# An adaLN transformer block on eight cores: the output projection of fourteen heads written as three fp32r products

## The chip, the cores and the metric

The kernel runs on all 8 cores of one Trainium2 chip. Each core computes 128 of the 1,024 token rows: the batch has 4 sequences of 256 tokens, and two cores share a sequence. There is no exchange between cores; each loads all the weights itself. The metric is the device time in microseconds (us) of the slowest core, as the median of several runs.

## The reference, cut to what matters

All inputs are float32; D = 512, 32 heads of 128, so INNER = 4096. The attention half of the block:

```
h    = layernorm(x) * (1 + ca) + sa
q, k = rms_norm(h @ Wq + bq, gq), rms_norm(h @ Wk + bk, gk)     # the norm runs over all 4096 columns
v    = h @ Wv + bv
attn = softmax(q k^T / sqrt(128))                                # 32 heads, 256 keys
out  = attn @ v                                                  # heads side by side: 4096 columns
x    = x + ga * (out @ Wo + bo)                                  # the output projection
```

Then a second layernorm, a 512 x 512 feed-forward product with eight low-rank additions, its gate gb, and a second residual. The modulation vectors sa, ca, ga, sb, cb, gb come from a small matrix, and ga and gb are kept at 0.25 or more in size.

## The kernel before, in words

The engines' programs are written out by hand, one in-order list per engine, and meet through semaphores; nothing reorders them. The first half of the time builds q^T and k^T for all heads. The second half is one loop over the heads, n = 0 to 31, called **steps** here.

In step n TensorE does, in this order: `transposes(n+1)` (the probabilities of head n+1, L856), `scores(n+3)` (L845), `values(n+6)` (six fp32r products of 128x512 that make the next piece of v, L819, up to n = 25), `weigh(n)` (probabilities times v, L866, into the one PSUM bank `o_bank`), and `project(n-1)` (head n-1's output times its 128 rows of Wo, L874, accumulated in `sum_bank`). In step 6 and step 12 a gate sum (L890) follows, in step 25 the columns of the second modulation (L898).

ScalarE in step n: `copy_pT(n+1)` (L395), `hi_wv(n+8)` (the fp32r high part of a piece of Wv, L346), `exp(n+3)` (L389), in every fourth step (n = 1, 5, 9, ... 25) `copy_v` (L384), and `copy_o(n)` (L401), which moves head n's output with its bias from `o_bank` to `oT`.

VectorE in step n: `maxima(n+3)` (row maxima of the scores, L589 and L592), `lo_wv(n+7)` (the fp32r low part of Wv, L538), in the steps n = 1, 5, 9, ... 25 `copy_v` (L603), `normalise(n+3)` (L597, L599), and extra work in some steps: `weigh_mod2` (L608, L611) in steps 2-5, 8-11, 14-17 and 20-23; `gate_sign` (L618, L620) and `gate_size` (L626) in steps 7 and 13; gating of the feed-forward weights and the like (L632 to L649) in steps 18, 19, 24 and 25; `modulation2` (L668) in step 26; `gate_wo` (L654) on the last three heads' Wo, then `gate_earlier` (L658) and `attention_part` (L663), from step 28 on.

The waits that matter here: `weigh(n)` overwrites `o_bank`, so it waits until `copy_o(n-1)` has read it (`o_ready`). `exp` waits for `maxima`, `normalise` for `exp`. Only the SP queue loads Wo: `load_wo(n)` (L240) waits until `project(n-4)` has freed its buffer, so the Wo rows of head 31 are asked for when `project(27)` is done. Heads 0 to 28 go to `sum_bank`; `gate_earlier` reads it when the 29 are summed, and on VectorE it stands behind `gate_wo(31)`. `attention_part` and TensorE's `add_part` (L904) follow, then the last projection, the second layernorm and the feed-forward product.

A value is split in two fp32r parts by writing it once as fp32r (high) and once as the value less the high part (low), and a product is then high x high + low x high + high x low. That is how the kernel before makes k and v; q, the scores, the weighing and the projection are fp32 products.

Of the kernel before, what the change touches and what calls it, by code (L numbers as in the profile page):

```python
# [6 lines left out]
F32 = mybir.dt.float32  # L7
F32R = mybir.dt.float32r
# [46 lines left out]
GB_STEP = MOD_STEP[3] + KT  # L55
MOD2_STEP = GB_STEP + 1
GATED_WO = H - 3
STREAM_ORDER = [(j, p) for p in range(PAIRS - 1) for j in "qk"] + [("k", PAIRS - 1), ("q", PAIRS - 1)]
SLOT = {item: i % RAW for i, item in enumerate(STREAM_ORDER)}
BY_HEAD = (("k", 0), ("k", 1))  # L60
# [9 lines left out]
def adaln_block(nc, x, c_col, wmod_early, wmod_late, wk, wq, wv, wo, vecs, rows, w_ffn, lora_a_t, lora_b_t, lora_w, out):  # L70
    ctx = ExitStack()
    with ctx:
# [3 lines left out]
        def sem(name):  # L76
# [14 lines left out]
        early = sb("early", [P, 4 * D])  # L91
        work = sb("work", [P, 8 * S])
        oT = sb("oT", [P, 2, OWN])
        rk = sb("rk", [P, S])
        ident = sb("ident", [P, P])
        ones = sb("ones", [P, P])
# [79 lines left out]
        diag_ready, rk_mm, rk_ready = sem("diag_ready"), sem("rk_mm"), sem("rk_ready")  # L176
        wv_hi, wv_lo, v_mm, v_copied, v_copied_dve = (
            sem("wv_hi"), sem("wv_lo"), sem("v_mm"), sem("v_copied"), sem("v_copied_dve"))
        wo_mm = sem("wo_mm")
        s_mm, max_done, negmax_done, exp_done, inv_done, prob_ready = (  # L180
            sem("s_mm"), sem("max_done"), sem("negmax_done"), sem("exp_done"), sem("inv_done"), sem("prob_ready"))
        t_mm, pT_copied, pv_mm, o_ready = sem("t_mm"), sem("pT_copied"), sem("pv_mm"), sem("o_ready")
# [114 lines left out]
        def _(act):  # L297
# [94 lines left out]
            def copy_pT(n):  # L392
# [2 lines left out]
                nc.scalar.activation(pT[n % 2], t_bank[n % 2][:, 0:S].rearrange("p (k q) -> p k q", k=TT),  # L395
                                     ACT.Copy).then_inc(pT_copied, 1)

            def copy_o(n):
                act.wait_ge(pv_mm, n + 1)
                after(act, wo_mm, n - 1)  # L400
                nc.scalar.activation(oT[:, n % 2], o_place(n), ACT.Identity,  # L401
                                     bias=vec[:, VEC_BV, n:n + 1]).then_inc(o_ready, 1)

            copy_v(0)
# [7 lines left out]
            for n in range(H):  # L412
                if n + 1 < H:
                    copy_pT(n + 1)
                if n + WV_SLOTS < CHUNKS:
                    hi_wv(n + WV_SLOTS)
                if n + AHEAD < H:
                    exp(n + AHEAD)
                if (n + LEAD) % KT == KT - 1 and n + LEAD < CHUNKS:
                    copy_v((n + LEAD) // KT)  # L420
                copy_o(n)

            nc.scalar.activation(table[:, 3:4], ones[:, 0:1], ACT.Sqrt)
# [16 lines left out]
        def _(dve):  # L440
# [160 lines left out]
            def copy_v(g):  # L601
                dve.wait_ge(v_mm, KT * (g + 1))
                nc.vector.tensor_copy(v[:, g, 1], v_bank[1][:, :]).then_inc(v_copied_dve, 1)  # L603

            def weigh_mod2(m, k):
                if k == 0:
                    dve.wait_ge(mod2_in, 16 * (m + 1))
                    ins = nc.vector.tensor_scalar(mod_acc[:, m], mod_w2[:, 0], silu[:, 2, 0:1], None, ALU.mult)  # L608
                else:
                    dve.wait_ge(mod2_weighed, KT * m + k)  # L610
                    ins = nc.vector.scalar_tensor_tensor(out=mod_acc[:, m], in0=mod_w2[:, k], scalar=silu[:, 2, k:k + 1],  # L611
                                                         in1=mod_acc[:, m], op0=ALU.mult, op1=ALU.add)
                ins.then_inc(mod2_weighed, 1)
# [64 lines left out]
            for n in range(H):  # L678
                if n + AHEAD < H:
                    maxima(n + AHEAD)  # L680
                if n + LEAD + 1 < CHUNKS:
                    lo_wv(n + LEAD + 1)
                for m in (L_GA, L_GB):
                    if n == GATE_STEP[m] + 1:
                        gate_sign(m)
                if (n + LEAD) % KT == KT - 1 and n + LEAD < CHUNKS:
                    copy_v((n + LEAD) // KT)
                if n + AHEAD < H:
                    normalise(n + AHEAD)
                for m in range(4):  # L690
                    if MOD_STEP[m] <= n < MOD_STEP[m] + KT:
                        weigh_mod2(m, n - MOD_STEP[m])
                for m in (L_GA, L_GB):
                    if n == GATE_STEP[m] + 1:
                        gate_size(m)
                if n == X_BO_STEP:
                    gate_bo()
                    gate_ffn(0)
                if n == X_BO_STEP + 1:
                    add_x()  # L700
                    gate_ffn(1)
                if n == GB_STEP:
                    gate_bias()
                    gate_ffn(2)
                if n == GB_STEP + 1:
                    gate_ffn(3)
                    gate_lora()
                if n == MOD2_STEP + 1:
                    modulation2()
                if GATED_WO <= n + 1 < H:  # L710
                    gate_wo(n + 1)
                if n == GATED_WO + 1:
                    gate_earlier()
# [29 lines left out]
        def _(pe):  # L743
# [115 lines left out]
            def weigh(n):  # L859
# [2 lines left out]
                pe.wait_ge(v_copied_dve, n // HPG + 1)  # L862
                if n + 1 < H:
                    after(pe, o_ready, n)
                for k in range(TT):
                    last = mm(o_place(n), v[:, n // HPG, k, n % HPG * HD:(n % HPG + 1) * HD],  # L866
                              pT[n % 2][:, k, :], start=k == 0, stop=k == TT - 1)
                last.then_inc(pv_mm, 1)

            def project(n):  # L870
                pe.wait_ge(o_ready, n + 1)
                if n < GATED_WO:
                    pe.wait_ge(wo_in[n % WO_RAW], 16 * (n // WO_RAW + 1))
                    mm(sum_bank[:, :], oT[:, n % 2], wo_raw[:, n % WO_RAW], start=n == 0, stop=n == GATED_WO - 1).then_inc(wo_mm, 1)  # L874
                    return
# [164 lines left out]
```

## Time and profile before

| | |
|---|---|
| runs before | 225.62, 225.89, 227.37 us; median 225.89 us |
| profiled execution | 225.09 us; span of its slowest core 223.3 us |
| spans of the 8 cores | 220.8 to 223.3 us |
| busy, share of the span | TensorE 97%, VectorE 66%, ScalarE 50% |
| mean granted TensorE clock | 0.992 on cores 0, 4 and 7, 1.000 on the others |
| the loop over heads (steps 1 to 31) | from 110.06 us to about 209 us |
| one plain step | 3.34 to 3.35 us |

The span is counted from the first to the last instruction of the slowest core; the profiled execution's own time is 1.8 us longer than its span. Busy time of TensorE comes from modelled ends, so starts of instructions are the safer reading: the time between two starts on one engine is what the first of them cost. All the times below are of core 0, the slowest.

### The profile page before, as it was taken

What the parts mean: (1) busy time and instruction counts of PE and PEld (TensorE: products, weight loads), DVE (VectorE), ACT (ScalarE), POOL (GpSimd) and SP (SyncE); (2) the same over time, 40 slices, a digit from 0 to 9 for tenths busy, and PEclk for the clock granted to TensorE, in tenths of its full rate; (3) what the DMA queues carried; (4) which work ended last, traced back from release to release, by engine and by line L of the source; (5) the groups of instructions that cost most, each with busy time, mean ns of one, the idle gap of its engine ahead of it and who ended that gap; (6) DMA issues with size and microseconds to landing.
All of it is one profiled execution on the core that took longest, in us unless ns stands there. A gap on an engine that the chain in (4) does not pass through costs nothing.

```text
span 223.3 us, 3998 instructions; the slowest of 8 cores (220.8 to 223.3 us)
## 1 busy us (share of the span) xinstructions
PE 216.2 (97%) x1366; PEld 185.5 (83%) x1366; DVE 146.7 (66%) x384; ACT 110.6 (50%) x253; POOL 0.9 (0%) x8
## 2 busy tenths in 40 slices
PE   6999999999999999999999999999999999989985
PEld 6999899999999999987877767776777777766865
DVE  2325866785787669834667757875868876755551
ACT  5022544544554354543666655665656665525420
POOL 1000000000000000000000000000000000000000
PEclk9999999999999999988999999999999999999999
DMA  5988979999986891096135689849747822313001
GB/s 106 325 286 301 320 243 264 303 241 278 349 262 222 283 309 77 1 270 200 50 94 164 144 270 369 244 147 359 151 105 193 307 62 83 94 50 121 21 0 47
DMA packets 17011, 43.07 MB, mean 193 GB/s; under 512 B 2144, under 2 KB 2656, under 8 KB 16352
## 3 DMA queue, kind: packets, MB, share of 16 engines
q1 hardware_dynamic: 16704, 42.30, 62.1%
q10 hardware_dynamic: 288, 0.52, 1.0%
q8 instruction: 11, 0.18, 0.4%
q14 instruction: 8, 0.07, 0.1%
HBM read 42.55 MB, written 0.26 MB: 192 GB/s over the span
## 4 chain that ended last, share of the span: by engine, by line
PE 83%; DMA 6%; DVE 4%; SPq 3%; issue 1%; ACT 1%; DVEq 0%; ACTq 0%
PE bank L819 20%; PE bank L761 19%; PE bank L756 11%; PE bank L874 10%; PE bank L845 6%; DMA lora_col<-lora_w 6%; PE bank L866 6%; PE bank L856 3%; PE bank L969 2%; SPq L227 1%; PE bank L909 1%; PE bank L890 1%; SPq L211 1%; PE bank L898 1%; DVE work L589 1%
## 5 line engine op out<-in xcount | busy, mean ns | idle before, releaser
L819 PE MATMUL bank<-w_hi,hcat 128*128 128x512 f32 x128 | 46.2, 442 | 0.3 <-DVE v L603 0.3
L761 PE MATMUL bank<-hcat,w_hi 128*128 128x256 f32 x240 | 44.8, 287 | 0.5 <-DVE w_lo L496 0.5
L761 PEld LDWEIGHTS bank<-hcat,w_hi 128*128 128x128 f32 x240 | 37.2, 191 | 0.7 <-issue 0.7
L761 PE MATMUL bank<-hcat,w_lo 128*128 128x256 f32 x120 | 33.9, 283 | 0.0
L756 PE MATMUL bank<-h,w_raw 128*128 128x128 f32 x256 | 31.2, 275 | 0.0
L756 PEld LDWEIGHTS bank<-h,w_raw 128*128 128x128 f32 x256 | 30.1, 192 | 0.1
L874 PE MATMUL bank<-wo_raw,oT 128*128 128x512 f32 x58 | 29.7, 594 | 0.0
L819 PEld LDWEIGHTS bank<-w_hi,hcat 128*128 128x128 f32 x128 | 24.4, 193 | 5.3 <-DVE v L603 0.7
L589 DVE CUSTOM_DVE_ANT_0 work<-bank,rk 128x256 f32<-128x256 f32 x32 | 13.6, 424 | 20.0 <-PE bank L845 17.2
L819 PE MATMUL bank<-w_lo,hcat 128*128 128x512 f32 x64 | 25.9, 405 | 0.0
L395 ACT ACTIVATE work<-bank 128x256 f32<-128x256 f32 x32 | 12.3, 383 | 26.0 <-PE bank L856 26.0
L389 ACT ACTIVATE work<-work,negmax,rms 128x256 f32<-128x256 f32 x32 | 19.2, 600 | 9.2 <-DVE negmax L592 9.0
L310 ACT ACTIVATE w_hi<-w_raw 128x1024 fp32r<-128x1024 f32 x14 | 14.8, 1057 | 17.1 <-issue 17.1
L761 PEld LDWEIGHTS bank<-hcat,w_lo 128*128 128x128 f32 x120 | 22.9, 191 | 0.0
L856 PEld LDWEIGHTS bank<-ident,work 128*128 128x128 f32 x64 | 8.7, 143 | 16.7 <-issue 11.5
L538 DVE TENSOR_TENSOR w_lo<-wv_raw,w_hi 128x512 fp32r<-128x512 f32 x32 | 21.8, 684 | 0.4 <-ACT w_hi L346 0.4
L866 PEld LDWEIGHTS bank<-work,v 128*128 128x128 f32 x128 | 19.0, 190 | 2.9 <-issue 0.6
L491 DVE TENSOR_TENSOR w_lo<-w_raw,w_hi 128x1024 fp32r<-128x1024 f32 x14 | 17.1, 1222 | 5.9 <-ACT w_hi L310 5.9
L866 PE MATMUL bank<-work,v 128*128 128x128 f32 x128 | 19.5, 275 | 0.2 <-ACT oT L401 0.2
L346 ACT ACTIVATE w_hi<-wv_raw 128x512 fp32r<-128x512 f32 x32 | 19.6, 623 | 0.0
L845 PE MATMUL bank<-kT,qT 128*128 128x256 f32 x64 | 18.9, 380 | 0.0
L337 ACT ACTIVATE work<-kT 128x512 f32<-128x512 f32 x15 | 9.4, 625 | 14.8 <-DVE kT L514 14.8
(132 smaller groups left out, 274.6 us busy)
## 6 DMA issues: line engine op xcount, KB each, us to landing
w_raw<-wq SPq DMA_DIRECT2D x16, 512.0 KB, 6.3
wv_raw<-wv SPq DMA_DIRECT2D x32, 256.0 KB, 6.9
wo_raw<-wo SPq DMA_DIRECT2D x32, 256.0 KB, 4.0
w_raw<-wk SPq DMA_DIRECT2D x14, 512.0 KB, 7.1
w_raw<-wmod_late SPq DMA_DIRECT2D x4, 1024.0 KB, 7.4
wv_raw<-wmod_early SPq DMA_DIRECT2D x4, 512.0 KB, 8.7
w_raw<-wk SPq DMA_DIRECT2D x4, 256.0 KB, 13.2
w_raw<-w_ffn SPq DMA_DIRECT2D x1, 1024.0 KB, 9.7
```

What stands on the lines that cost most here:

```text
L346: nc.scalar.activation(hi_chunk[:, c % WV_SLOTS], raw_chunk[:, c % WV_SLOTS], ACT.Copy).then_inc(wv_hi, 1)
L389: nc.scalar.activation(prob[n % PROBS], scaled[n % 2], ACT.Exp, scale=rms[:, 4, 0:1], bias=negmax[:, n % 2:n % 2 + 1], accum_out=rowsum[:, ...
L491: nc.vector.tensor_tensor(lo_pair[:, p % SPLIT], raw_pair[:, SLOT["k", p]], hi_pair[:, p % SPLIT].bitcast(F32), ALU.subtract).then_inc(w_l ...
L538: nc.vector.tensor_tensor(lo_chunk[:, s], raw_chunk[:, s], hi_chunk[:, s].bitcast(F32), ALU.subtract).then_inc(wv_lo, 1)
L589: nc.vector.tensor_tensor_reduce(scaled[i], s_bank[i][:, 0:S], rk[:, :], 1.0, LOWEST, ALU.mult, ALU.max, rowmax[:, i:i + 1]).then_inc(max_ ...
L756: return mm(q_place(n), raw_pair[:, SLOT["q", n // 2], n % 2, k, :], h[:, k, 0:OWN], start=k == 0, stop=k == KT - 1)
L761: last = mm(k_place(n), lhs[:, s, n % 2, k, :], hcat[:, k, rhs], start=k == 0 and i == 0, stop=k == KT - 1 and i == 2)
L819: last = mm(v_bank[t][:, :], hcat[:, k, lhs], rhs[:, s], start=k == 0 and i == 0, stop=k == KT - 1 and i == 2)
L845: mm(s_bank[n % 2][:, 0:S], qT[:, n], kT[:, n], start=True, stop=True).then_inc(s_mm, 1)
L856: last = nc.tensor.transpose(t_bank[n % 2][:, k * P:(k + 1) * P], prob[n % PROBS][:, k * P:(k + 1) * P], ident[:])
L866: last = mm(o_place(n), v[:, n // HPG, k, n % HPG * HD:(n % HPG + 1) * HD], pT[n % 2][:, k, :], start=k == 0, stop=k == TT - 1)
L874: mm(sum_bank[:, :], oT[:, n % 2], wo_raw[:, n % WO_RAW], start=n == 0, stop=n == GATED_WO - 1).then_inc(wo_mm, 1)
```

## The change: what it does

`SPLIT_WO` holds the odd heads 1, 3, ... 27, fourteen of them. For such a head n:

- ScalarE writes `wo_hi` (Wo rows as fp32r, 128x512) in `hi_wo(n)`, just ahead of `copy_o(n)`, and `copy_o(n)` writes its output as fp32r into `oT_hi`. `hi_wo(n)` waits for the load of Wo.
- VectorE writes `wo_lo` (128x512) in `lo_wo(n)`, behind `normalise(n+3)` of step n, and `oT_lo` (128x128, read from `o_bank` with the bias added) in `lo_o(n)`, in step n+1 behind `maxima(n+4)`.
- TensorE's `project(n)` becomes three fp32r products of 128x512 in place of one fp32 product, and waits for `wo_lo` and `oT_lo`. `weigh(n+1)` waits for `lo_o(n)` too, as that still reads `o_bank`.

Even heads, and heads 29 to 31, stay as they were. There is one buffer of each new tile.

```
+SPLIT_WO = set(range(1, GATED_WO, 2))
...
+            def hi_wo(n):
+                act.wait_ge(wo_in[n % WO_RAW], 16 * (n // WO_RAW + 1))
+                after(act, wo_mm, n - 1)
+                nc.scalar.activation(wo_hi[:, :], wo_raw[:, n % WO_RAW], ACT.Copy).then_inc(wo_hi_done, 1)
+
             def copy_o(n):
                 act.wait_ge(pv_mm, n + 1)
                 after(act, wo_mm, n - 1)
-                nc.scalar.activation(oT[:, n % 2], o_place(n), ACT.Identity,
+                nc.scalar.activation(oT_hi[:, :] if n in SPLIT_WO else oT[:, n % 2], o_place(n), ACT.Identity,
                                      bias=vec[:, VEC_BV, n:n + 1]).then_inc(o_ready, 1)
...
+                if n in SPLIT_WO:
+                    hi_wo(n)
                 copy_o(n)
...
+            def lo_wo(n):
+                dve.wait_ge(wo_hi_done, n // 2 + 1)
+                nc.vector.tensor_tensor(wo_lo[:, :], wo_raw[:, n % WO_RAW], wo_hi[:, :].bitcast(F32), ALU.subtract).then_inc(wo_lo_done, 1)
+
+            def lo_o(n):
+                dve.wait_ge(o_ready, n + 1)
+                nc.vector.scalar_tensor_tensor(out=oT_lo[:, :], in0=o_place(n), scalar=vec[:, VEC_BV, n:n + 1],
+                                               in1=oT_hi[:, :].bitcast(F32), op0=ALU.add, op1=ALU.subtract).then_inc(o_lo_done, 1)
...
                 if n + AHEAD < H:
                     maxima(n + AHEAD)
+                if n - 1 in SPLIT_WO:
+                    lo_o(n - 1)
                 if n + LEAD + 1 < CHUNKS:
                     lo_wv(n + LEAD + 1)
...
                 if n + AHEAD < H:
                     normalise(n + AHEAD)
+                if n in SPLIT_WO:
+                    lo_wo(n)
...
                 if n + 1 < H:
                     after(pe, o_ready, n)
+                if n - 1 in SPLIT_WO:
+                    pe.wait_ge(o_lo_done, n // 2)
...
             def project(n):
                 pe.wait_ge(o_ready, n + 1)
+                if n in SPLIT_WO:
+                    pe.wait_ge(wo_lo_done, n // 2 + 1)
+                    pe.wait_ge(o_lo_done, n // 2 + 1)
+                    for lhs, rhs in ((oT_hi, wo_hi), (oT_lo, wo_hi), (oT_hi, wo_lo)):
+                        last = mm(sum_bank[:, :], lhs[:, :], rhs[:, :], start=False, stop=False)
+                    last.then_inc(wo_mm, 1)
+                    return
```

Line numbers of the changed kernel differ from those of the profile, as lines were added. Three places show where the new work stands.

VectorE before, end of step 5 and start of step 6. L603 is `copy_v`, L597 and L599 `normalise`, L611 `weigh_mod2`, the two L589 and L592 `maxima`, L538 `lo_wv`.

```order
L603 COPY v<-bank 128x512
L597 RECIPROCAL rowinv<-rowsum 128x1
L599 TENSOR_SCALAR work<-work,rowinv 128x256
L611 SCALAR_TENSOR_TENSOR early<-w_raw,silu,early 128x512
L589 ISA work,rowmax<-bank,rk 128x256
L589 ISA rowmax 128x1
L592 TENSOR_TENSOR negmax<-rowmax,rms 128x1
L538 TENSOR_TENSOR w_lo<-wv_raw,w_hi 128x512
```

The same place in the changed kernel; L619 is `lo_wo(5)`, L623 `lo_o(5)`, the others are the same in order.

```order
L615 COPY v<-bank 128x512
L609 RECIPROCAL rowinv<-rowsum 128x1
L611 TENSOR_SCALAR work<-work,rowinv 128x256
L619 TENSOR_TENSOR wo_lo<-wo_raw,wo_hi 128x512
L632 SCALAR_TENSOR_TENSOR early<-w_raw,silu,early 128x512
L601 ISA work,rowmax<-bank,rk 128x256
L601 ISA rowmax 128x1
L604 TENSOR_TENSOR negmax<-rowmax,rms 128x1
L623 SCALAR_TENSOR_TENSOR oT_lo<-bank,vec,oT_hi 128x128
L550 TENSOR_TENSOR w_lo<-wv_raw,w_hi 128x512
```

`lo_wo` came in ahead of `weigh_mod2` and of the next step's `maxima`, and `lo_o` between `maxima` and `lo_wv`.

ScalarE in the changed kernel, steps 27 and 28: `copy_pT(28)`, `exp(30)`, `hi_wo(27)` (L406), `copy_o(27)`, `copy_pT(29)`, `exp(31)`.

```order
L400 ACTIVATE work<-bank 128x256
L394 ACTIVATE work,rowsum<-work,negmax,rms 128x256
L406 ACTIVATE wo_hi<-wo_raw 128x512
L411 ACTIVATE oT_hi<-bank,vec 128x128
L400 ACTIVATE work<-bank 128x256
L394 ACTIVATE work,rowsum<-work,negmax,rms 128x256
```

`hi_wo(27)` stands where `copy_o(27)` began before, behind `exp(30)`.

TensorE in the changed kernel, from `weigh(27)` to `transposes(30)`: L893 is `weigh`, L908 the fp32 `project(26)`, L881 `transposes`, L870 `scores(31)`, the three L903 `project(27)`.

```order
L893 MATMUL bank<-work,v 128x128 x2
L908 MATMUL bank<-wo_raw,oT 128x512
L881 MATMUL bank<-ident,work 128x128 x2
L870 MATMUL bank<-kT,qT 128x256
L893 MATMUL bank<-work,v 128x128 x2
L903 MATMUL bank<-wo_hi,oT_hi 128x512
L903 MATMUL bank<-wo_hi,oT_lo 128x512
L903 MATMUL bank<-wo_lo,oT_hi 128x512
L881 MATMUL bank<-ident,work 128x128 x2
```

One L908 of head 27 has become three L903; in this stretch no `values` stand between `scores` and `weigh`.

## Rows read from the trace of the kernel before

**Rows 1.** The page's chain that ended last: shares of the span by engine

```profile
PE 83%; DMA 6%; DVE 4%; SPq 3%; issue 1%; ACT 1%; DVEq 0%; ACTq 0%
```

**Rows 2.** Timeline, TensorE in steps 3 and 4 (start us, us, engine, line, operation)

```profile
116.97 0.60 PE L845 MATMUL bank<-kT,qT 128*128 128x256 f32 x2
...
117.87 0.40 PE L819 MATMUL bank<-w_lo,hcat 128*128 128x512 f32 x1
...
118.80 0.60 PE L866 MATMUL bank<-work,v 128*128 128x128 f32 x4
...
119.24 1.02 PE L874 MATMUL bank<-wo_raw,oT 128*128 128x512 f32 x2
...
120.10 0.38 PE L856 MATMUL bank<-ident,work 128*128 128x128 f32 x2
```

**Rows 3.** Timeline: one ScalarE high part, one VectorE subtraction reading PSUM

```profile
127.49 0.62 ACT L346 ACTIVATE w_hi<-wv_raw 128x512 fp32r<-128x512 f32 x1
...
221.06 0.29 DVE L740 TENSOR_TENSOR wv_raw<-bank,row_bc 128x128 f32<-128x128 f32 x1 [0.64 <-PE bank L988]
```

**Rows 4.** Timeline, ScalarE and VectorE from step 5 to `weigh(6)`; last: `maxima` in step 4

```profile
126.18 0.36 ACT L401 ACTIVATE oT<-bank,vec 128x128 f32<-128x128 f32 x1
...
126.49 0.35 DVE L599 TENSOR_SCALAR work<-work,rowinv 128x256 f32<-128x256 f32 x1
...
126.75 0.74 DVE L611 SCALAR_TENSOR_TENSOR early<-w_raw,silu,early 128x512 f32<-128x512 f32 x1
...
127.64 0.42 DVE L589 CUSTOM_DVE_ANT_0 work<-bank,rk 128x256 f32<-128x256 f32 x1
...
128.19 0.69 DVE L538 TENSOR_TENSOR w_lo<-wv_raw,w_hi 128x512 fp32r<-128x512 f32 x1
...
128.84 0.60 PE L866 MATMUL bank<-work,v 128*128 128x128 f32 x4
...
120.95 0.42 DVE L589 CUSTOM_DVE_ANT_0 work<-bank,rk 128x256 f32<-128x256 f32 x1 [0.75 <-PE bank L845]
```

**Rows 5.** Timeline, steps 7 to 8, 13 to 14, and VectorE at step 20

```profile
134.78 0.69 DVE L626 SCALAR_TENSOR_TENSOR h<-early,h 128x512 f32<-128x512 f32 x1
...
136.61 0.61 PE L866 MATMUL bank<-work,v 128*128 128x128 f32 x4
...
156.52 0.68 DVE L626 SCALAR_TENSOR_TENSOR h<-early,h 128x512 f32<-128x512 f32 x1
...
157.12 0.42 DVE L589 CUSTOM_DVE_ANT_0 work<-bank,rk 128x256 f32<-128x256 f32 x1
...
157.76 0.60 PE L866 MATMUL bank<-work,v 128*128 128x128 f32 x4
...
176.65 0.42 DVE L589 CUSTOM_DVE_ANT_0 work<-bank,rk 128x256 f32<-128x256 f32 x1 [0.20 <-PE bank L845]
```

**Rows 6.** Timeline, steps 26 to 30, all engines

```profile
198.46 0.42 DVE L589 CUSTOM_DVE_ANT_0 work<-bank,rk 128x256 f32<-128x256 f32 x1 [1.17 <-PE bank L845]
...
200.69 0.41 PE L856 MATMUL bank<-ident,work 128*128 128x128 f32 x2 [0.96 <-DVE mod L668]
...
202.83 0.35 ACT L401 ACTIVATE oT<-bank,vec 128x128 f32<-128x128 f32 x1
...
203.32 0.68 PE L866 MATMUL bank<-work,v 128*128 128x128 f32 x4
...
203.84 1.02 PE L874 MATMUL bank<-wo_raw,oT 128*128 128x512 f32 x2
...
204.90 0.33 SPq L240 DMA_DIRECT2D wo_raw<-wo  x1
...
207.76 0.69 DVE L654 TENSOR_TENSOR wo_raw<-wo_raw,h 128x512 f32<-128x512 f32 x1 [1.09 <-DMA wo_raw<-wo]
```

**Rows 7.** DMA issues: Wo of head 9, issued at 130.3 (count, KB, us to landing)

```profile
wo_raw<-wo SPq DMA_DIRECT2D x1, 256.0 KB, 10.2
```

**Rows 8.** Windows ahead of the loop (PE, PEld, DVE, ACT, POOL busy, PEclk, DMA, GB/s)

```profile
100.00:104.00 4.00, 4.00 (x17) 3.33 (x16) 1.68 (x7) 1.75 (x4) 0.00 (x0) 0.75 0.99 296
```

More of the change, by code:

```diff
@@ L93, in adaln_block @@
         oT = sb("oT", [P, 2, OWN])
+        oT_hi = sb("oT_hi", [P, OWN], F32R)
+        oT_lo = sb("oT_lo", [P, OWN], F32R)
+        wo_hi = sb("wo_hi", [P, D], F32R)
+        wo_lo = sb("wo_lo", [P, D], F32R)
         rk = sb("rk", [P, S])
@@ L178, in adaln_block @@
             sem("wv_hi"), sem("wv_lo"), sem("v_mm"), sem("v_copied"), sem("v_copied_dve"))
-        wo_mm = sem("wo_mm")
+        wo_mm, wo_hi_done, wo_lo_done, o_lo_done = sem("wo_mm"), sem("wo_hi_done"), sem("wo_lo_done"), sem("o_lo_done")
         s_mm, max_done, negmax_done, exp_done, inv_done, prob_ready = (
```

## The prediction, as it was made before the result

> **What bounds the kernel now.** I read the chain that ended last first: TensorE holds 83% of it, VectorE 4% [rows 1]. So what TensorE does in the loop over heads is paid in full, and the other engines cost something only where TensorE waits for them. Next I read TensorE's timeline of a plain step [rows 2]: the starts of scores, values, weigh, project and the next transposes follow one another without an idle note, so a shorter `project` shortens the step. Then I read VectorE in the steps where it has extra work [rows 4, 5], because the change puts two operations per odd head there, and one of them now stands in front of `weigh`. Last the end of the loop [rows 6], where TensorE no longer has `values` to do while it waits.
>
> **TensorE's gain.** The fp32 product costs 120.10 - 119.24 = 0.86 us. The last four fp32r products of 512 columns before `weigh` take 118.80 - 117.87 = 0.93, 0.23 each [rows 2], so three cost 0.70. Entering fp32r from fp32 costs nothing visible: from scores (half of an 0.86 product, 0.43) to the third fp32r product are 0.90 us, which is 0.43 + 2 x 0.23. The gain is 0.16 per odd head. Bounds: starts are given to 0.01, so a product may be 0.22 and the gain 0.20; if the three lose 0.16 or more between fp32 neighbours, it is 0. The row of 0.23 is the same operation and shape, so I take it. Heads 1 to 23, projected in steps 2 to 24, give 12 x 0.16 = -1.9 us (0 to -2.4); heads 25 and 27 are counted at the end.
>
> **New work beside.** `hi_wo` is the operation of L346 on the same shape, 0.62 us [rows 3]; `lo_wo` is that of L538, 0.69 [rows 4], and since back-to-back VectorE operations overlap a little (a 0.68 us one starts the next 0.60 later, 157.12 - 156.52 [rows 5]) it pushes what follows by 0.60. `lo_o` is not in the trace. Below it lies the 128x128 subtraction reading PSUM, 0.29 [rows 3], above it the 128x256 `maxima`, 0.42 [rows 4]. It has a per-partition scalar as well, and at 512 columns that operation takes 0.74 (L611) against 0.69 [rows 4]; so 0.29 + 0.06 = 0.35. The Trainium skill (VectorE: DVE Perf Modes, The TRN2 errata) gives (N+151)/0.96 for a two-tensor fp32 operation, 0.29 us at N = 128 as an estimate, which says that a 128-column operation is mostly fixed cost. By it the sum below would be about 0.5 us lower.
>
> **The deadline on VectorE.** In an even step, `weigh` now waits for `lo_o`, which stands behind `maxima`. In step 6 `maxima` starts at 127.64, the next operation 0.55 later, so `lo_o` would end at 127.64 + 0.55 + 0.35 = 128.54. TensorE restarts 0.14 after the operation it waits for (copy_o ends 202.83 + 0.35 = 203.18, weigh starts 203.32 [rows 6]), so 128.68 against 128.84 [rows 4]. VectorE may be about 0.16 us late; beyond that TensorE waits, and a `weigh` restarted from a wait takes 0.08 more (203.84 - 203.32 = 0.52 [rows 6] against 119.24 - 118.80 = 0.44 [rows 2]). How late VectorE is depends on the odd step before it, which now also holds `lo_wo`:
>
> - Plain odd steps and those with `weigh_mod2` alone (before steps 2, 4, 12, 16, 24): VectorE idles 0.75 before the next `maxima` [rows 4], `lo_wo` takes 0.60 of that. No wait.
> - Odd steps with `copy_v` and `weigh_mod2` (before steps 6, 10, 18, 22): L611 at 126.75 runs up to the next `maxima` at 127.64. ScalarE begins `hi_wo` where `copy_o` began, 126.18, and ends at 126.80; `lo_wo` 126.82; L611 127.42; free 0.68 later, 128.10: 0.46 late. TensorE waits 0.46 - 0.16 + 0.08 = 0.38. Four of them: 1.5.
> - Step 7, with the gate: L626 at 134.78 moves to 135.38, `maxima` to 135.98, `lo_o` ends at 136.88, weigh 137.02 for 136.61 [rows 5], with the 0.08 a wait of 0.49.
> - Step 13, gate and `copy_v`: L626 156.52 to 157.12, `maxima` 157.12 to 157.72, `lo_o` ends 158.62, weigh 158.76 for 157.76: 1.08.
> - Step 19: VectorE idles only 0.20 before the next `maxima` [rows 5], so it is 0.40 late and step 20 waits 0.32.
>
> Together 3.4 us of waits in seven even steps, in place of the 0.16 that each step gains. ScalarE has room for `hi_wo` there: its next work, `copy_pT`, waits for TensorE's transposes of the next step.
>
> **The end of the loop.** Step 26: `lo_o(25)` ends at 198.46 + 0.55 + 0.35 = 199.36, weigh restarts at 199.50, and project ends at 199.50 + 0.52 + 0.70 = 200.72. TensorE waited until 200.69 anyway, for `modulation2` (0.96 idle) [rows 6]; cost about 0, and no gain for head 25. Step 27: `hi_wo(27)` takes the place of `copy_o(27)` at 202.83 and ends at 203.45; `lo_wo` 203.47; `maxima(31)` 204.07; `lo_o(27)` ends 204.97; `weigh(28)` 205.11 in place of 203.32: 1.79 late. With the project's 0.16 the signal that head 27 is done comes 1.63 late. On it hangs the load of head 31's Wo (issued 204.90), for which `gate_wo(31)` waits (207.76, 1.09 idle, ended by the DMA) [rows 6]; behind that in VectorE's order stand `gate_earlier` and `attention_part`, and then the whole tail. So +1.6.
>
> **Sum.** -1.9 + 3.4 + 1.6 + 0 = +3.1 us on the profiled execution's 225.09, that is 228.2. The median of the three runs, 225.89, lies 0.8 above that execution; on the median the forecast is **229.0**. Bounds of the gain (+1.9, -0.5) and of `lo_o` (eight places at +0.07 or -0.06, about +-0.5) carry the sum from +2.1 to +5.5, so 228.0 to 231.4 on the median; both upper ends together are unlikely.
>
> **Rivals.**
>
> - VectorE keeps up (the other side, not slower). It decides at 0.16 us of lateness: if `lo_wo` pushes what follows by some 0.35 or less, steps 6, 10, 18, 20 and 22 don't wait. Then the loop gains 1.9 and the end loses some 0.6 for `hi_wo` alone: 225.89 - 1.3 = 224.6, no change by the bound. For it: VectorE is 4% of the chain [rows 1]. Against it: the same operation takes 0.69 [rows 4], and those steps have no idle time in front of `maxima`. Chance 0.10.
> - Half of the waits: either the load for head 31 is not what sets the end, or the waits in the middle overlap with time TensorE already lost. It gives +1.4, 227.3. Against the first: the 1.09 idle before L654 [rows 6]. Chance 0.18.
> - The clock. Just ahead of the loop, in 100 to 104 us, the granted clock's mean is 0.75 [rows 8], so half of those 4 us ran at 1.2 GHz. The wait at step 28 is the longest new one. If 2 us or twice that were again run at half speed, 1 to 2 us of work are lost: 230.5. Against it: no fall at the 0.96 us wait of step 27. Chance 0.07.
> - The change doesn't give the products for less: each switch between fp32 and fp32r exposes something that the long run of six in `values` hides. The gain is 0 and the sum +5: 230.9. Chance 0.07.
> - The products cost much less: they run at the pace of their weight loads and not of their columns, as cheap as the four 128-column products of `weigh`, 0.44 / 4 = 0.11 [rows 2]. Then a head gains 0.86 - 0.33 = 0.53, the twelve 6.4, the end loses 1.8 - 0.5 = 1.3, and the sum is -1.7: 224.2. Against it: 0.23 in each `values` [rows 2]. Chance 0.02. The Trainium skill (TensorE: Matmul & The Clock Gate, Back-to-back issue gap) has such a rule: some 131 ns for 512 columns in a stream of weight loads and products. The trace disagrees, with 0.23.
> - A smaller matter inside the forecast: `hi_wo` needs Wo about a step earlier than the projection did. Head 9's load took 10.2 us [rows 7] and would land at about 140.5, when ScalarE comes to it; if it lands later, step 10 waits so much more.
>
> **Numbers.** The forecast's case, +2.1 to +4.5, has 0.56. About 1%, 2.3 us, is what a measurement of this kernel can tell from no change. Slower by over 1%: forecast, clock and the useless products, 0.56 + 0.07 + 0.07, less what the forecast's low bound leaves within 1%: 0.68. Within 1%: the half, VectorE keeping up, and that edge: 0.27. Faster by over 1%: 0.05, for a gain at its upper bound with no waits. The range reaches down to the half of the waits less 0.7 for a cheaper `lo_o` and gain (226.6) and up past the useless products (231.0); it leaves out VectorE keeping up, the cheap products and the double upper end, under 2 in 10.
>
> **What would show it.** Three products of `project` at 0.23 each between weigh and transposes; in steps 6, 8, 10, 14, 18, 20 and 22 an idle TensorE ahead of weigh, released by `lo_o`, about 0.4 each and 1.0 in step 14, and none in steps 2, 4, 12, 16, 24; VectorE without idle time before those `maxima`; `weigh(28)` 1.8 late, and the load of head 31's Wo and everything after it late by 1.6. I am wrong if `lo_o` ends before `values` do in those steps, if the end of the loop finds another cover, or if the three products take more or less than 0.70.

## The result and the profile after

| | before | after |
|---|---|---|
| median of six runs, us | 225.72 (224.50 to 227.37) | 230.47 (229.73 to 231.31) |
| ratio, 95% interval | 1 | 1.0211 (1.0181 to 1.0241) |
| profiled execution, us | 225.09 | 231.31 |
| spans of the 8 cores, us | 220.8 to 223.3 | 225.0 to 229.5 |

The change makes the kernel 2.1% slower, some 4.8 us. Executions in which the cores of one die ran at a lower clock throughout are left out of every time and ratio here. The page of the changed kernel, of its slowest core (5), gives busy time, share of the span and instructions, and then the chain that ended last:

```profile
PE 218.9 (95%) x1380; PEld 189.7 (83%) x1380; DVE 157.4 (69%) x412; ACT 117.9 (51%) x267; POOL 0.9 (0%) x8
...
PE 65%; DVE 14%; DMA 10%; issue 5%; SPq 3%; ACT 1%; DVEq 0%
```

VectorE is busy for 69% of the span, little more than the 66% of before, yet it holds 14% of the chain where it held 4% [rows 1]. The cores differ more than before, in span and in clock:

```profile
core: us from the first to the last instruction, mean granted TensorE clock
...
core 2: 226.1 us, clock 1.000
...
core 4: 225.0 us, clock 1.000
core 5: 229.5 us, clock 0.978
```

Of the 4.5 us between the spans of cores 4 and 5, 2.4 lie ahead of the loop: step 1 begins at 108.75 on core 4 and at 111.15 on core 5. Over all profiles of this case it begins anywhere from 107.7 to 111.9 (before: 107.8 to 110.1). What sets this scatter is not shown here; the terms below leave it out, as they count from the start of step 1.

Core 4 lost neither clock nor time on a late load in the loop, so the terms of the sum are read there. First its TensorE in step 2, the plain case (start us, us, engine, line, operation; L893 is `weigh`, L903 the three products, L881 `transposes`):

```profile
114.13 0.61 PE L893 MATMUL bank<-work,v 128*128 128x128 f32 x4
114.49 0.47 PE L903 MATMUL bank<-wo_hi,oT_hi 128*128 128x512 f32 x1
114.80 0.39 PE L903 MATMUL bank<-wo_hi,oT_lo 128*128 128x512 f32 x1
115.03 0.39 PE L903 MATMUL bank<-wo_lo,oT_hi 128*128 128x512 f32 x1
115.26 0.38 PE L881 MATMUL bank<-ident,work 128*128 128x128 f32 x2
```

From `weigh` to `transposes` are 1.13 us; before, they were 120.10 - 118.80 = 1.30 [rows 2]. The second and the third product cost 0.23 each, `weigh` and the first together 0.67. The gain is 0.17. Busy times are modelled: a product of 0.39 is followed 0.23 later, 0.16 ahead of its noted end, so an idle note shows some 0.16 less than the delay. Next, step 13 to 14 of the same core, VectorE and the `weigh` that waits for it, and behind that all of core 4's waits of TensorE for `lo_o` from 109 to 206 us (us in total, times, longest; the view counts waits over 0.15):

```profile
155.44 0.69 DVE L619 TENSOR_TENSOR wo_lo<-wo_raw,wo_hi 128x512 fp32r<-128x512 f32 x1
156.04 0.69 DVE L647 SCALAR_TENSOR_TENSOR h<-early,h 128x512 f32<-128x512 f32 x1
...
156.65 0.42 DVE L601 CUSTOM_DVE_ANT_0 work<-bank,rk 128x256 f32<-128x256 f32 x1
...
157.18 0.34 DVE L623 SCALAR_TENSOR_TENSOR oT_lo<-bank,vec,oT_hi 128x128 fp32r<-128x128 f32 x1
...
157.67 0.68 PE L893 MATMUL bank<-work,v 128*128 128x128 f32 x4 [0.83 <-DVE oT_lo L623]
...
PE bank L893 <- DVE oT_lo L623: 4.2, 7, 1.6
```

`lo_wo`, `gate_size`, `maxima` and `lo_o` stand back to back, with no idle note, and TensorE starts 0.15 after `lo_o` ends. `lo_wo` pushes what follows by 156.04 - 155.44 = 0.60. The seven waits counted are those of steps 6, 8, 10, 14, 18, 26 and 28; steps 20 and 22 have one of 0.08 and 0.14 each. The table is worked out from the starts of `transposes`, one per step, after less before on the same core; the forecast's numbers are its gains and waits netted.

| step | forecast, us | core 4 | the other cores |
|---|---|---|---|
| 2, 4, 12, 16, 24 | -0.16 each | -0.16 to -0.19 | -0.14 to -0.19 |
| 6, 18, 22 | +0.22 each | +0.21 to +0.22 | the same |
| 8 | +0.33 | +0.31 | +0.31 to +0.32 |
| 10 | +0.22 | +0.21 | +0.11 to +1.17 |
| 14 | +0.92 | +0.91 | the same |
| 20 | +0.16 | +0.13 | +0.12 to +0.14 |
| 26 | 0 | 0.0 | 0.0 on core 2, +0.87 to +1.08 on six |
| 27 | 0 | 0.0 | 0.0 on core 2, +0.23 to +1.85 on six |
| 28 | +1.63 | +1.63 | +1.12 to +1.63 |
| 29 | 0 | -0.43 | the same |
| steps 1 to 29 | +3.1 | +2.55 | core 2 +3.57, six +4.06 to +4.96 |
| behind the loop | in the 1.63 | +0.63 | +0.22 to +0.44 |

Two places answer for what the forecast lacks. TensorE of core 4 at the end of the loop (L932 is `modulation2`'s sixteen one-column products, L870 `scores`), with VectorE's and SP's part in the load of Wo(31):

```profile
195.91 1.84 PE L932 MATMUL bank<-ones,early 128*128 128x1 f32 x16
197.61 0.42 PE L881 MATMUL bank<-ident,work 128*128 128x128 f32 x2
197.87 0.60 PE L870 MATMUL bank<-kT,qT 128*128 128x256 f32 x2
199.54 0.68 PE L893 MATMUL bank<-work,v 128*128 128x128 f32 x4 [1.07 <-DVE oT_lo L623]
...
200.76 0.38 PE L881 MATMUL bank<-ident,work 128*128 128x128 f32 x2
...
205.16 0.68 PE L893 MATMUL bank<-work,v 128*128 128x128 f32 x4 [1.63 <-DVE oT_lo L623]
...
206.57 0.33 SPq L245 DMA_DIRECT2D wo_raw<-wo  x1
...
209.42 0.69 DVE L675 TENSOR_TENSOR wo_raw<-wo_raw,h 128x512 f32<-128x512 f32 x1 [2.15 <-DMA wo_raw<-wo]
```

The wait for `modulation2`, 0.96 ahead of `transposes` in step 27 [rows 6], is gone; a wait of 1.07 ahead of `weigh(26)` has taken its place, and `transposes` come no later for it. The same stretch on core 5, and under it the granted clock there (windows of 2 us; the column after the five engines' busy times):

```profile
200.25 0.60 PE L870 MATMUL bank<-kT,qT 128*128 128x256 f32 x2
201.92 1.20 PE L893 MATMUL bank<-work,v 128*128 128x128 f32 x4 [1.07 <-DVE oT_lo L623]
...
203.34 0.63 PE L903 MATMUL bank<-wo_hi,oT_lo 128*128 128x512 f32 x1
203.77 0.63 PE L903 MATMUL bank<-wo_lo,oT_hi 128*128 128x512 f32 x1
204.19 0.63 PE L881 MATMUL bank<-ident,work 128*128 128x128 f32 x2
...
200.00:202.00 2.00, 0.93 (x7) 0.56 (x6) 1.09 (x5) 0.83 (x2) 0.00 (x0) 0.82 0.25 90
202.00:204.00 2.00, 2.00 (x7) 1.80 (x8) 0.66 (x4) 0.62 (x3) 0.00 (x0) 0.50 0.00 0
204.00:206.00 2.00, 2.00 (x8) 1.62 (x7) 0.29 (x1) 0.39 (x1) 0.00 (x0) 0.50 0.24 35
```

The wait is the same 1.07, but the work behind it runs at 1.2 GHz: a product takes 0.43 in place of 0.23. Six of the eight cores show this, and only there are steps 26 and 27 longer. Core 5, the slowest, has the longest such stretch and loses 4.96 - 2.55 = 2.4 us by it; the five others, with the excess of their step 10 taken off, lose 1.3 to 1.6. The second place is step 10, where core 2 lost 1.17, and other runs up to 3.6.

### The profile page after: what moved, and what is told of

Read it like the earlier page. It is cut to its first block, busy times and chain, and to the rows that moved or that the text cites. A ratio compares the mean times of both kernels' runs of the same rounds, so it can differ in the third digit from the quotient of the medians.

```text
span 229.5 us, 4081 instructions; the slowest of 8 cores (225.0 to 229.5 us)
## 1 busy us (share of the span) xinstructions
PE 218.9 (95%) x1380; PEld 189.7 (83%) x1380; DVE 157.4 (69%) x412; ACT 117.9 (51%) x267; POOL 0.9 (0%) x8
## 4 chain that ended last, share of the span: by engine, by line
PE 65%; DVE 14%; DMA 10%; issue 5%; SPq 3%; ACT 1%; DVEq 0%
PE bank L786 15%; PE bank L844 14%; PE bank L781 9%; DMA lora_col<-lora_w 6%; PE bank L893 6%; PE bank L870 5%; PE bank L903 5%; PE bank L908 3%; DMA w_raw<-wk 3%; PE bank L881 2%; DVE work L601 2%; DVE v L615 2%; PE bank L1003 2%; DVE early L632 1%; PE bank L943 1%
## 5 line engine op out<-in xcount | busy, mean ns | idle before, releaser
L893 PEld LDWEIGHTS bank<-work,v 128*128 128x128 f32 x128 | 19.2, 199 | 9.3 <-issue 7.4
L893 PE MATMUL bank<-work,v 128*128 128x128 f32 x128 | 21.1, 289 | 3.9 <-DVE oT_lo L623 3.7
L400 ACT ACTIVATE work<-bank 128x256 f32<-128x256 f32 x32 | 12.3, 385 | 21.7 <-PE bank L881 21.1
L870 PE MATMUL bank<-kT,qT 128*128 128x256 f32 x64 | 19.4, 388 | 0.0
L881 PEld LDWEIGHTS bank<-ident,work 128*128 128x128 f32 x64 | 9.1, 147 | 11.6 <-issue 8.7
L908 PE MATMUL bank<-wo_raw,oT 128*128 128x512 f32 x30 | 16.2, 625 | 0.0
```

The source lines that it names most:

```text
L870: mm(s_bank[n % 2][:, 0:S], qT[:, n], kT[:, n], start=True, stop=True).then_inc(s_mm, 1)
```

## The experiments

Theory A: the forecast's waits of VectorE are +2.5 us in the loop and up to 0.6 behind it, and the rest of the 4.8 comes from two things that strike some cores only, the half clock behind the wait of step 26 and loads that come late for step 10 (at first held to be head 9's Wo alone). Rival B: the rest is a broad cost of the new work (memory, semaphores, products). Rival C: the half clock belongs to the load on the engine or to the length of a wait, not to this place. Ratios are against runs of the kernel before on the same chip. "Loop" is steps 1 to 29 and "tail" all that is behind them, core by core, against the same core in the profile of before.

### Heads 25 and 27 left out

```
-SPLIT_WO = set(range(1, GATED_WO, 2))
+SPLIT_WO = set(range(1, 24, 2))
```

> The same change without heads 25 and 27, so that the loop's last six steps are as before. If the waits of weigh on VectorE in the middle are worth what the trace of the change shows (+0.21 in steps 6, 18, 22, +0.31 in step 8, +0.9 in step 14, +0.13 in step 20, -0.17 in the others) and the rest of the loss lies in steps 25 to 30, the time is 1.4 us above before, about 227.1, and no core has a half-clock stretch in steps 26 to 28. Rival, the loss is spread over the kernel (weights that arrive later, ScalarE's and VectorE's added work): it stays near +4, 229.5.

Steps 2 to 24 were as after, steps 25 to 30 differed from before by nothing, and no core lost clock there. On the two cores where step 10 was not late (+0.09 and +0.11) the loop was +1.32 and +1.29, so the middle of the loop is worth that much. Two times, 229.94 and 227.89 us, are too few for a ratio. Step 10 cost +0.09 to +3.60 by core, and the slowest core, 7, was the one with 3.60. So in this profile (229.94) a single step on a single core kept the time close to that of the whole change.

### Head 27 alone left out

```
+SPLIT_WO = set(range(1, 26, 2))
```

> Heads 1 to 25 split, head 27 not. The theory that the clock falls after the wait of weigh(26) on lo_o(25): the cores that have the half-clock stretch in the change have it here too, in steps 26 and 27, and the time is 1.4 plus 1 to 1.5, about 228.4. Rival, the fall belongs to the wait in step 28 (head 27): no such stretch, since the wait at step 26 is covered by the wait for modulation2, and 227.1 as without both heads.

229.68 us, 1.0165 (1.0112 to 1.0217). TensorE's `weigh(26)` on cores 0 and 1:

```profile
202.19 0.68 PE L893 MATMUL bank<-work,v 128*128 128x128 f32 x4 [1.07 <-DVE oT_lo L623]
...
201.95 1.19 PE L893 MATMUL bank<-work,v 128*128 128x128 f32 x4 [1.07 <-DVE oT_lo L623]
```

All cores wait 1.07; on cores 1 and 6 the clock falls, on the other six not, and where it does not, step 26 costs nothing. The forecast's zero for step 26 was right as long as the clock held.

### Head 25 alone left out

```
+SPLIT_WO = set(range(1, 24, 2)) | {27}
```

The counts that the waits ask for follow the shorter list, here and below.

> Heads 1 to 23 and 27 split, head 25 not. By the theory that the wait of step 26 lets the clock fall: no half-clock stretch in steps 26 and 27; weigh(28) 1.8 late as before, so 1.4 + 1.6 = 3.0 above before, 228.7. Rival, the wait of step 28 does it: the stretch is still there, behind step 28, and the time is 230.

230.26 us, 1.021 (1.010 to 1.032). No core lost clock in steps 26 to 28. TensorE of core 4 (L933 the one-column products, L882 `transposes`, L894 `weigh`):

```profile
194.95 1.84 PE L933 MATMUL bank<-ones,early 128*128 128x1 f32 x16
...
199.77 0.41 PE L882 MATMUL bank<-ident,work 128*128 128x128 f32 x2 [0.96 <-DVE mod L690]
...
204.19 0.68 PE L894 MATMUL bank<-work,v 128*128 128x128 f32 x4 [1.63 <-DVE oT_lo L624]
```

Step 28's wait of 1.63 is longer than the 1.07 and the clock holds, which speaks against rival C's length of a wait there. The time stayed up all the same, within a wide interval, as on core 1, the slowest, the load of head 9 was late. There, the DMA issue of Wo(9) (count, KB, us to landing), ScalarE's `hi_wo(9)` and TensorE's `weigh(10)` with the granted clock behind it:

```profile
wo_raw<-wo SPq DMA_DIRECT2D x1, 256.0 KB, 12.3
...
141.13 0.63 ACT L407 ACTIVATE wo_hi<-wo_raw 128x512 fp32r<-128x512 f32 x1 [1.45 <-DMA wo_raw<-wo]
...
144.09 1.19 PE L894 MATMUL bank<-work,v 128*128 128x128 f32 x4 [2.21 <-DVE oT_lo L624]
...
144.00:146.00 2.00, 1.91 (x7) 1.75 (x8) 1.63 (x4) 0.78 (x3) 0.00 (x0) 0.50 0.65 250
```

A load that took 12.3 us held ScalarE, VectorE and TensorE in turn, and TensorE, idle for 2.21, came back at half clock: step 10 +3.32. (With heads 25 and 27 left out, the core of +3.60 also came back at half clock, from a wait of 2.46; from waits up to 1.58 in step 10 no core did.)

### Other loads out of the way of head 9's Wo

On SP's queue the feed-forward weights (1024 KB) were issued in step 4 and the low-rank factors (2 x 256 KB) in step 5, just ahead of Wo(9).

```
-                if n == HPG:
+                if n == 2 * HPG:
                     sp.dma_start(ffn, w_ffn).then_inc(ffn_in, 16)
-                if n == HPG + 1:
+                if n == 3 * HPG + 2:
                     sp.dma_start(lora_a, lora_a_t).then_inc(lora_in, 16)
```

> The change as it is, but the loads of the feed-forward weights and of the two low-rank matrices are asked for in steps 8 and 14 of the SP queue's list instead of 4 and 5, so that they no longer stand ahead of head 9's Wo. If the extra loss in step 10 (0.1 to 3.6 us by core) is ScalarE waiting for that load: step 10 is +0.21 on every core like steps 6, 18 and 22, and the time falls by 0.5 to 2 against the change, to about 229. Rival, the loss in step 10 belongs to VectorE's copy_v and weigh_mod2 alone, or to the load of the modulation weights: it stays, 230.5.

Wo(9)'s load on core 1, and `hi_wo(9)` there, now without a wait:

```profile
wo_raw<-wo SPq DMA_DIRECT2D x1, 256.0 KB, 5.9
...
140.50 0.62 ACT L406 ACTIVATE wo_hi<-wo_raw 128x512 fp32r<-128x512 f32 x1
```

Step 10 cost +0.09 to +0.22 on all eight cores, as forecast for the wait alone, so its excess came from loads that the moved ones had held up. Head 9's Wo is not the only one: between the feed-forward weights and the low-rank factors, SP also issues the modulation weights (1024 KB) for which VectorE's `weigh_mod2(8)` waits, ahead of step 9's work. The experiment frees both, so its stated rival, the modulation weights, is not ruled out by it. The traces tell them apart. Core 2 of the changed kernel (step 10 +1.17): `weigh_mod2(8)`, `hi_wo(9)` and `weigh(10)`, and under them `weigh_mod2(8)` on the same core before:

```profile
138.71 0.49 DVE L629 TENSOR_SCALAR early<-w_raw,silu 128x512 f32<-128x512 f32 x1 [1.99 <-DMA w_raw<-wmod_late]
...
140.85 0.62 ACT L406 ACTIVATE wo_hi<-wo_raw 128x512 fp32r<-128x512 f32 x1
...
143.79 0.68 PE L893 MATMUL bank<-work,v 128*128 128x128 f32 x4 [1.10 <-DVE oT_lo L623]
...
138.24 0.49 DVE L608 TENSOR_SCALAR early<-w_raw,silu 128x512 f32<-128x512 f32 x1 [2.19 <-DMA w_raw<-wmod_late]
```

Wo(9) was there when ScalarE came to it; only VectorE's wait of 1.99 stands ahead of the late `lo_o(9)`. Before, a wait of 2.19 cost core 2 some 0.1. In the four profiles with `lo_o` and `lo_wo` in the change's places and the loads not moved, step 10 cost 0.4 or more on 18 cores: on all 18 VectorE had stood for the modulation weights (0.37 to 3.17), on 12 ScalarE then also waited for Wo(9) (0.19 to 1.45); the worst, +3.60 and +3.32, had both. The Trainium skill (DMA: Bandwidth & Descriptors, Issuing engines are not separate DMA queues) says that transfers end up on the same 16 DMA engines and interleave there; 12.3 and 5.9 us for the same 256 KB agree with that. The time was 230.52 us, 1.0198 (1.0144 to 1.0253): six cores again lost clock at step 26. With either mishap alone in it the time was thus near that of the whole change; for the late loads alone (head 25 left out) the interval is too wide to say more.

### Both taken out

Head 25 left out and the loads moved, the two edits above together.

> Both accidents taken out of the change: head 25 stays fp32 (no long wait ahead of weigh(26)) and the two sets of loads that cross the load of head 9's Wo are issued four and nine steps later. If the forecast's waits are the rest, each core's loop is longer by 1.5 net up to step 25 (even steps 2, 4, 12, 16, 24 at -0.17; 6, 8, 10, 14, 18, 20, 22 at +0.1 to +0.9), 0 in step 26, +1.6 in step 28, -0.43 in step 29, together +2.5, with some +0.3 in the tail: ratio 1.011 to 1.014. Rival: the half-clock stretch comes at the wait of step 28 in its place, or the moved loads cost what they save: 1.018 to 1.022 as with the whole change.

228.88 us, 1.0113 (1.0074 to 1.0151). The loop was +2.47 to +2.60 on all eight cores and no core lost clock in it; the tail was +0.05 to +1.57 by core, with a load of Wo(31) of 2.35 to 3.71. The ratio is 0.0113 x 225.8 = 2.6 us (1.7 to 3.4). This is theory A's first half measured by itself; the even loop leaves rival B nothing there. The other 4.8 - 2.6, about 2 us with some 1 us to either side, are put down to the two mishaps. How they share it this does not tell, as with either one left in the time was about the same. The moved loads are not quite proved neutral, as the next run shows.

### The loads moved in the kernel before

> The kernel before with the two sets of loads moved and nothing else: a control for the rearranged version. Nothing in the kernel before waits for Wo in the middle of the loop, so 1.000 (0.997 to 1.003). Rival: the moved loads are themselves worth part of the rearranged version's gain: 0.995 or less.

225.43 us, 0.9976 (0.9950 to 1.0002). The loop was the same within 0.04 on six cores and 0.11 shorter on cores 2 and 3, in step 10. No difference can be told, though half a per cent of gain is not excluded.

### The two VectorE operations, one at a time

`lo_wo` left out; the third product takes `wo_hi`, so the low part of Wo is not in the sum:

```
-                if n in SPLIT_WO:
-                    lo_wo(n)
...
-                    for lhs, rhs in ((oT_hi, wo_hi), (oT_lo, wo_hi), (oT_hi, wo_lo)):
+                    for lhs, rhs in ((oT_hi, wo_hi), (oT_lo, wo_hi), (oT_hi, wo_hi)):
```

> lo_wo is left out (the third product takes wo_hi in its place), the rest of the change stays, lo_o behind maxima. If lo_wo's 0.6 us on VectorE is what makes lo_o late: steps 6, 18, 20 and 22 become -0.17, step 8 too, step 14 falls from +0.91 to about +0.35, step 28 from +1.62 to +1.09; step 26 keeps its wait, and the half-clock stretch there with it on some cores; about 1.5 to 2.5 us under the change. Rival, lo_o's own place and length suffice for the wait: steps 6, 18 and 22 stay above 0.

227.95 us, 1.0065 (1.0018 to 1.0111). Steps 6, 18, 20 and 22 went to -0.14 to -0.20, step 14 from +0.91 to +0.31, step 28 from +1.63 to +1.07. These are the 0.60 that `lo_wo` pushes, where there is that much to give back. Step 8 gained 0.06 to 0.18, and step 10 was again late, by up to 1.91. The wait of 1.07 at step 26 stayed, and three cores lost clock.

`lo_o` left out with its waits; the second product takes `oT_hi`, so the low part of the heads' outputs is not in the sum:

```
-                if n - 1 in SPLIT_WO:
-                    lo_o(n - 1)
...
-                if n - 1 in SPLIT_WO:
-                    pe.wait_ge(o_lo_done, n // 2)
```

> lo_o is left out with the waits on it (the second product takes oT_hi in its place), lo_wo stays. TensorE then never waits for VectorE ahead of weigh: all even steps -0.17 with step 8, 14 and 26 among them, step 28 +0.4 (hi_wo ahead of copy_o), no half-clock stretch in step 26, about 1.5 under before, plus what step 10 loses to head 9's Wo. Rival, VectorE's lateness costs by another way, through prob or wv: steps 6 to 22 stay above 0.

225.95 us, 0.9983 (0.9951 to 1.0015). The even steps 2 to 24 gain 0.14 to 0.19 (step 8 on three cores 0.07), but for step 10, which was late by 0.35 to 1.36 on four cores: on core 3 ScalarE waited 1.18 for Wo(9), on the other three VectorE had stood 1.92 to 2.98 for the modulation weights. So the loop was -1.32 to -1.52 on the four timely cores, as expected, and -0.93 to +0.14 on the others, and the time did not fall. Step 28 costs +0.38, for ScalarE's `hi_wo(27)` alone, and step 29 another +0.17. So `lo_wo` does no harm while nothing that TensorE waits for stands close behind it. The damage is the new deadline, with `lo_wo` ahead of it.

### `lo_o` ahead of `maxima`

```
+                if n - 1 in SPLIT_WO:
+                    lo_o(n - 1)
                 if n + AHEAD < H:
                     maxima(n + AHEAD)
-                if n - 1 in SPLIT_WO:
-                    lo_o(n - 1)
```

> All 14 heads split, lo_o(n-1) ahead of maxima(n+3) on VectorE instead of behind it. If it is the place of lo_o that makes weigh wait, and VectorE's lateness itself costs nothing (its other work has a step or more of slack): no wait in steps 6, 8, 10, 18, 20, 22 and 26, about 0.5 left in step 14, and 1.1 left at step 28, where hi_wo and lo_wo of head 27 still stand ahead: -1.9 + 0.5 + 1.1, about 225.4, no half-clock stretch in step 26. Rival, VectorE is over its limit in those steps whatever the order, since maxima only moves later and the scores behind it wait: +2.5 or more, 228.5.

227.79 us, 1.0086 (1.0048 to 1.0124), more than the 225.4 expected. Steps 6, 8, 18 and 22 gain 0.16 to 0.19, as the plain ones do (step 8 on one core 0.07); step 14 costs 0.38, step 20 0.16 to 0.20, step 28 1.09. No core waits at `weigh(26)`, and none lost clock there. TensorE of core 4 waits for `lo_o` twice in the window, in all:

```profile
PE bank L893 <- DVE oT_lo L623: 1.4, 2, 1.1
```

against seven times and 4.2 before the swap. A third wait, 0.12 in step 20, where none was expected, is too short for the view. The loop was -0.30 on core 4, as expected; step 10 was again late on others, by up to 1.46, and with it the loop +1.45.

### A balanced version

`lo_o(n-1)` goes first in VectorE's step, `lo_wo(n-1)` moves from the end of the odd step to behind `maxima` of the even one, head 13 (whose step holds the gate) and heads 25 and 27 stay fp32, and the loads are moved: eleven split heads.

```
+SPLIT_WO = set(range(1, 24, 2)) - {13}
...
+                if n - 1 in SPLIT_WO:
+                    lo_o(n - 1)
                 if n + AHEAD < H:
                     maxima(n + AHEAD)
                 if n - 1 in SPLIT_WO:
-                    lo_o(n - 1)
+                    lo_wo(n - 1)
...
-                if n in SPLIT_WO:
-                    lo_wo(n)
```

> Heads 1 to 23 without 13 (eleven), lo_o first, lo_wo(n) in step n+1 behind maxima, and the loads moved as in the other run. If each of the four causes (the place of lo_o, lo_wo in the steps with copy_v, head 9's load, the end of the loop) is what I take it for, no step is longer than before and eleven are 0.17 shorter: 1.9 under before, ratio 0.992. Rival, moving lo_wo makes project wait in steps 18 to 24: ratio 0.997 to 1.005.

224.24 us, 0.9921 (0.9883 to 0.9958). The loop was -1.75 to -1.90 on six cores; on the two others step 16 was late by 1.18 and 0.34. There VectorE had stood 2.59 and 1.75 us in step 15 for the next modulation weights: with the loads moved, a late load can still strike in another place. A second time:

> The rearranged version a second time with more rounds. Eleven heads at -0.17 make -1.9 on 225.7: 0.992. Rival: the first answer was chance: 0.997 or more.

223.47 us, 0.9882 (0.9848 to 0.9916). VectorE and TensorE of core 4 there, steps 5 and 6, and the page's chain (L633 is `weigh_mod2`, L624 `lo_o(5)`, L602 `maxima`, L620 `lo_wo(5)`, L551 `lo_wv`, L894 `weigh(6)`):

```profile
127.65 0.74 DVE L633 SCALAR_TENSOR_TENSOR early<-w_raw,silu,early 128x512 f32<-128x512 f32 x1
...
128.32 0.34 DVE L624 SCALAR_TENSOR_TENSOR oT_lo<-bank,vec,oT_hi 128x128 fp32r<-128x128 f32 x1
128.58 0.41 DVE L602 CUSTOM_DVE_ANT_0 work<-bank,rk 128x256 f32<-128x256 f32 x1
...
129.11 0.69 DVE L620 TENSOR_TENSOR wo_lo<-wo_raw,wo_hi 128x512 fp32r<-128x512 f32 x1
...
129.71 0.69 DVE L551 TENSOR_TENSOR w_lo<-wv_raw,w_hi 128x512 fp32r<-128x512 f32 x1
129.73 0.60 PE L894 MATMUL bank<-work,v 128*128 128x128 f32 x4
...
PE 83%; DMA 7%; DVE 4%; SPq 3%; issue 1%; ACT 1%; DVEq 0%; ACTq 0%
```

`lo_o` now ends a microsecond ahead of `weigh`, which has no idle note, and VectorE is back at 4% of the chain. Nearly every split head gives its 0.17; the loop is -1.78 to -1.94 on all cores, eleven times 0.17. To see whether the moved loads are needed for this, they were put back and head 9 left out instead:

> The rearranged version without the moved loads: head 9 stays fp32 instead, ten heads are split (1 to 23 without 9 and 13). If the balance of VectorE's work is the gain and not the loads, ten times -0.17 make -1.7: 0.9925. Step 10 is then at 0 and no head's Wo is late. Rival: the moved loads did it: 0.997 or more.

224.07 us, 0.9926 (0.9891 to 0.9961), with ten heads: the loop is -1.67 to -1.75 on six cores, so the gain does not need the moved loads. On the two others step 10 cost 0.45 with no head 9 to split, behind 1.91 and 1.83 of VectorE's wait for the modulation weights. Both versions beat the kernel before.

## Why the prediction was right or wrong

The measured 230.47 lies in the range, 1.5 above the forecast and just inside the upper end. Step by step:

- **The gain of the products.** Forecast 0.16 per head, measured 0.17. The rival of useless products is out, and so is the one at 0.11 each.
- **The new operations.** `hi_wo` 0.62, `lo_wo` 0.69 with a push of 0.60, `lo_o` 0.345 against 0.35. The per-partition scalar and the nearest row were worth adding; by the estimate of 0.29 from the Trainium skill (VectorE: DVE Perf Modes, The TRN2 errata) the sum would have come out lower still.
- **The deadline on VectorE.** On core 4 the seven steps named each cost within 0.03 of the forecast, and the five others none. The idle notes there are 0.08 to 0.24, and 0.83 in step 14, less than the 0.4 and 1.0 that the prediction asked to see: it gave the delay, and the note starts at a modelled end, some 0.16 later. The rivals of a VectorE that keeps up and of half the waits are out.
- **Step 28 and the end.** The signal came 1.63 late, as forecast, and the tail took it whole. On core 4 the load of Wo(31) is issued 3.85 behind the start of step 28, where it was 2.22, and its `gate_wo` (L675) starts 6.70 behind it, where it was 4.81: 1.63 for the signal and 0.26 for a load of 2.82 in place of 2.56. The 0.43 that step 29 gains on TensorE (`weigh(29)` no longer waits for `copy_o`, 0.20 before) gives nothing back, as the end hangs on the load; in the table the +0.63 behind the loop takes it up again. The end is 1.63 - 0.43 + 0.63 = +1.8 for the 1.6 forecast, on six others +1.4 to +1.6, and +0.9 on core 5, where the half clock ran into step 28.
- **The failed step: "cost about 0" in step 26.** The count of microseconds was right where the clock held, as core 4 shows. What was missed is where TensorE stands idle. Before, `weigh(26)` and an fp32 `project` ran between the one-column products and the wait; now the wait comes two `transposes` and two `scores` products behind them, and on six of eight cores the clock fell, which cost 1.3 to 2.4 us. The clock rival had the price (1 to 2 us) and the time (230.5), but a chance of 0.07 and the wrong place, step 28. Its counter-argument, no fall at the 0.96 wait of step 27, was taken from a wait that the change itself moved.
- **The "smaller matter" of head 9.** It was seen and its load's landing was put within a few tenths of its deadline, yet it got no price. The other late load, the modulation weights for which VectorE stood 0.9 to 2.2 us on all cores before, was not seen: next to free there, it counts once `lo_o` stands behind it. Beyond the forecast's wait the two cost 0 to 1 us in the profile of the result and up to 3.4 in others, by core and run.
- **The sum.** On core 4, which had neither mishap, loop and tail together are +2.55 + 0.63 = +3.2 against the +3.1 forecast, and as time the mechanism alone measured 2.6 (1.7 to 3.4). The result is 4.8. The forecast lacked some 2 us of mishaps. The range held by luck: it reached to 231.0 for products that gain nothing, which did not happen.

The table of steps that the prediction asked to see was there. The fall of the clock was not among the things by which it would have been shown wrong.

## What to carry to other kernels

Moving work to an engine that is 66% busy on average costs what its busiest steps cost: lay out each step's order up to the instruction that the bound engine waits for, and put the new operation that it waits for first and the long one behind. When a wait moves, ask what the engine did just ahead of it, not only how long it is. And where the slowest of eight cores sets the time, a mishap that strikes one core at random is paid nearly every time, so a load that lands within tenths of its new deadline, or that holds an engine ahead of one, deserves a term of its own.

## What the runs showed of the hardware

- **The clock at the wait of step 26.** Of 32 profiled cores on which TensorE waited 1.07 us straight behind the one-column products, `transposes` and `scores` (after, the loads moved, `lo_wo` left out, head 27 left out), 17 fell to 1.2 GHz there. Of 80 in the ten other profiles, where `weigh(26)` and `project(25)` ran in between and the wait that followed was 0.95 to 1.13, none fell in steps 26 to 28, at the waits of 1.63 in step 28 neither. Which part of the work ahead decides, and why 15 of the 32 were spared, was not separated and stays open.
- **The price of the two levels.** A 512-column fp32r product started 0.23 after the one before it at full clock and 0.43 at half clock. The Trainium skill (TensorE: Matmul & The Clock Gate, Wait — 56ns, not 53.3ns?) gives 215.7 and 426.7 ns from start to start for 512 columns; 0.43 agrees, and 0.23 lies 0.014 above.
- **A 256 KB load**, Wo(9), took 4.6 to 8.2 us on the 40 cores of the five profiles with the 1.5 MB of other loads moved away, and 7.4 to 12.8 on the 72 of the nine profiles with them ahead of it on the same queue.
